# A four-layer graph network on one core: rows gathered by full tiles of edges, with items that point at them

### What is the reference?

```python
h = jnp.maximum(_layernorm(x, axis=-1), 0.0)
x = x + _L0_gnn_ref(h, src, dst, edge_type_8, edge_weight1, L0_gnn_weight, L0_gnn_h_bias, L0_gnn_loop_weight)
h = jnp.maximum(_layernorm(x, axis=-1), 0.0)
x = x + _L1_gnn_ref(h, L1_gnn_weight, edge_weight1, src, dst, edge_type_16)
h = jnp.maximum(_layernorm(x, axis=-1), 0.0)
x = x + _L2_gnn_ref(h, L2_gnn_weight1, L2_gnn_weight2, src, dst)
h = jnp.maximum(_layernorm(x, axis=-1), 0.0)
x = x + _L3_gnn_ref(h, node_type_4, edge_type_8, src, dst, L3_gnn_Wk, ...)

# layers 0 and 1: a message per edge, weighted, summed by destination
m = (proj[etype, edge_src] + h_bias) * attention
agg = jax.ops.segment_sum(m, edge_dst, num_segments=feat.shape[0])
# layer 2: sums over neighbours, from degrees and edges alone
copy_sum = jax.ops.segment_sum(h_src, dst, num_segments=N)
inner_sum = jax.ops.segment_sum(h_src * feat_n[dst], dst, num_segments=N)
# layer 3: attention with a softmax over the edges of a destination
ex = jnp.exp(a - amax[dst])
alpha = ex / denom[dst]
h = jax.ops.segment_sum(m * alpha[:, :, None], dst, num_segments=n)
```

### What was edited?

- A tile of gathered rows is now 128 sorted edges without padding, 806 tiles instead of 832, in a ring of 64 tiles. What TensorE and VectorE go through are items, a window together with a tile that holds edges of it, in 832 places; an item finds its tile by an address in a register, and edges of other windows drop out of its one-hot matrix. Rows and weights are loaded by tile, one load per group, types and destinations by item, into two halves.
- The last two steps gather 6 tiles and none.
- The address of an item's sum in PSUM also serves as the count of cleared blocks that TensorE waits for.
- The counts of a window are evicted and cleared in one ScalarE operation each, instead of four.
- Layer 2 loads its blocks into four buffers of 6 or 7 windows, instead of two of 12 or 13, and its keys are made singly in layer 3's table stage.
- The update and the normalisation of nodes run by halves; layer 3's relation products are made before layer 1's edges; the first rows are staged before the table of windows is made.

The core of the diff:

```diff
+ACC0 = 4
...
+PARTS = ((0, 7), (7, 13), (13, 19), (19, 25))
+HALVES = ((0, 2 * WPB), (2 * WPB, NW))
+RING = 64
+TAIL = EC % 16
...
+        def load_rows(sp, g):
+
+            sp.dma_start(recs[:, bass.ds(g.n * G, G), :], records[bass.ds(g.n * (G * P), G * P), :].rearrange("(j p) r -> p j r", p=P)).then_inc(s_rows[g.half], 16)
+
         def store_table(sp, lay, table, width):
 
             rows = table.rearrange("(w p r) d -> w p (r d)", p=P, r=width // table.shape[1])
             for w in range(NW):
                 sp.wait_ge(lay.taken[w % 2], w // 2 + 1)
                 sp.dma_start(rows[w], piece(w, width)).then_inc(lay.stored[w % 4], 16)
+                if lay is L[0] and w == 16:
+                    sp.wait_ge(s_sorted, 1)
+                    for h in range(2):
+                        load_rows(sp, Group(0, h))
...
-                sp.dma_start(recs[:, bass.ds(g.n * G + k, 1), :].rearrange("p o r -> p (o r)"),
-                             records[bass.ds(starts[k], P), :]).then_inc(s_recs[g.half], 16)
+                sp.dma_start(item_recs[:, g.half * G + k, :], records[bass.ds(starts[k], P), :]).then_inc(s_recs[g.half], 16)
...
-            for n in range(2 * QUADS):
-                g, i = n // 2, n % 2
+            for m in range(4 * QUADS):
+                g, i = m // 4, m % 4
                 if g > 0:
-                    sp.wait_ge(s_block_used, n - 1)
-                cols = (SW, NW - SW)[i] * P
+                    sp.wait_ge(s_block_used, m - 3)
+                half_of = i // 2
+                cols = slice((PARTS[i][0] - half_of * SW) * P, (PARTS[i][1] - half_of * SW) * P)
                 for q in range(min(4, NW - 4 * g)):
-                    sp.dma_start(block_in[i][:, q, 0:cols], counts[2 * (4 * g + q) + i][:, 0:cols]).then_inc(s_block[i], 16)
+                    sp.dma_start(block_in[i][:, q, :], counts[2 * (4 * g + q) + half_of][:, cols]).then_inc(s_block[i], 16)
...
-                for b in range(-(-n_win // 4)):
-                    n = min(4, n_win - 4 * b) * P
-                    last = nc.scalar.activation(to[:, b * BANK:b * BANK + n], bank(b)[:, 0:n], ACT.Copy)
-                last.then_inc(s_counts, 1)
+                nc.scalar.activation(to[:, 0:n_win * P], work[:, 0:n_win * P], ACT.Copy).then_inc(s_counts, 1)
                 act.wait_ge(s_counts, k * NW + w + 1)
-                for b in range(-(-n_win // 4)):
-                    n = min(4, n_win - 4 * b) * P
-                    last = nc.scalar.activation(bank(b)[:, 0:n], zeros[:, 0:n], ACT.Copy)
-                last.then_inc(lay.flushed, 1)
+                nc.scalar.activation(work[:, 0:n_win * P].rearrange("p (s c) -> p s c", c=P), zeros[:, 0:P].unsqueeze(1).broadcast_to([P, n_win, P]), ACT.Copy).then_inc(lay.flushed, acc_at(w + 1) - acc_at(w))
...
-            with pool.Fori(0, TURNS) as it:
-                for h in range(2):
-                    pool.wait_ge(lay.staged, it * 2 + (h + 1))
+            if k == 0:
+                pool.wait_ge(lay.summed, 1)
+            turns = EC // (RING // G * G)
+            with pool.Fori(0, turns) as it:
+                for q in range(RING // G):
+                    pool.wait_ge(lay.staged, it * (RING // G) + (q + 1))
                     pool.sem_inc(pool_held, 1)
-                    for j in range(G):
-                        pool.indirect_dma_start(ring[:, h, j, 0:D], None, table,
-                                                bass.IndirectOffsetOnAxis(stage_row[h][:, j:j + 1], 0)).then_inc(lay.gathered[h], 16)
+                    gather_group(pool, lay, table, q, G)
+            for n in range(turns * (RING // G), -(-EC // G)):
+                pool.wait_ge(lay.staged, n + 1)
+                gather_group(pool, lay, table, n % (RING // G), min(G, EC - n * G))
+
+        def gather_group(pool, lay, table, q, many):
+
+            for j in range(many):
+                at = (q * G + j) * DW
+                pool.indirect_dma_start(ring[:, at:at + D], None, table,
+                                        bass.IndirectOffsetOnAxis(stage_row[q % 2][:, j:j + 1], 0)).then_inc(lay.gathered[q % 2], 16)
...
-                    _, needs = nc.values_load_multi_w_load_instructions(
-                        need[0:1, bass.ds(at, G)], engines=[pe.engine], min_val=1, max_val=NW,
+                    _, offs_ = nc.values_load_multi_w_load_instructions(
+                        acc_off[0:1, bass.ds(at, G)], engines=[pe.engine], min_val=acc_at(0), max_val=acc_at(NW - 1),
...
-                        pe.wait_ge(lay.flushed, needs[j] & 31)
+                        pe.wait_ge(lay.flushed, offs_[j] & 2047)
...
+                    _, slots = nc.values_load_multi_w_load_instructions(
+                        slot_off[0:1, bass.ds(at, G)], engines=[pe.engine], min_val=0, max_val=(RING - 1) * DW,
+                        skip_runtime_bounds_check_because="slots are below RING")
                     pe.wait_ge(s_weighed, it * 2 + (first + h + 1))
                     pe.sem_inc(pe_held, 1)
                     for j in range(G):
-                        last = nc.tensor.matmul(acc[:, bass.ds(offs_[j], DW)], hot[h][:, j, :], ring[:, h, j, :],
+                        last = nc.tensor.matmul(acc[:, bass.ds(offs_[j], DW)], hot[h][:, j, :], ring[:, bass.ds(slots[j], DW)],
...
-                g, i = n // 2, n % 2
+            for m in range(4 * QUADS):
+                g, i = m // 4, m % 4
                 many = min(4, NW - 4 * g)
                 pe.wait_ge(s_block[i], 16 * (g * 4 + many))
                 if i == 0 and g >= 2:
                     pe.wait_ge(s_catT, g - 1)
-                n_win = (SW, NW - SW)[i]
-                for j in range(n_win):
+                if m == 2:
+                    pe.wait_ge(L[2].norm, 2)
+                first, end = PARTS[i]
+                for j in range(first, end):
                     for odd in range(min(2, many)):
                         n_cols = (many + 1 - odd) // 2 * P
-                        last = nc.tensor.matmul(acc[odd * D:(odd + 1) * D, g % 2 * BANK:g % 2 * BANK + n_cols], hd[:, i * SW + j, :], block_in[i][:, odd:many:2, j * P:(j + 1) * P],
-                                                start=(i == 0 and j == 0), stop=(i == 1 and j == n_win - 1))
+                        last = nc.tensor.matmul(acc[odd * D:(odd + 1) * D, g % 2 * BANK:g % 2 * BANK + n_cols], hd[:, j, :], block_in[i][:, odd:many:2, (j - first) * P:(j - first + 1) * P],
+                                                start=(j == 0), stop=(j == NW - 1))
...
+        def keys_dve(dve, steps, piece):
+
+            after = steps.after
+            i = piece // 4
+            if i < 2:
+                at = (first_b, last_b)[i]
+                spans = key[:, 1:COLS + 1].rearrange("p (t c) -> p t c", c=2)
+                if piece % 4 == 0:
+                    after(nc.vector.scalar_tensor_tensor(node, winrow[:, :], float(P), at[:, :], ALU.mult, ALU.add))
+                elif piece % 4 == 1:
+                    after(nc.vector.tensor_scalar(geq[:, :], at[:, :], MAXLOC, None, ALU.is_lt))
+                elif piece % 4 == 2:
+                    after(nc.vector.scalar_tensor_tensor(geq[:, :], at[:, :], 0.0, geq[:, :], ALU.is_ge, ALU.mult))
+                else:
+                    after(nc.vector.scalar_tensor_tensor(spans[:, :, i], node, 1.0, geq[:, :], ALU.add, ALU.mult))
+            elif piece == 8:
+                after(nc.vector.tensor_tensor(geq[:, :], first_b[:, :], last_b[:, :], ALU.is_equal))
+                nc.vector.memset(key[:, 0:1], -1.0)
+                after(nc.vector.memset(key[:, COLS + 1:COLS + 2], -1.0))
+            elif piece == 9:
+                after(nc.vector.scalar_tensor_tensor(last_b[:, :], geq[:, :], 512.0, last_b[:, :], ALU.mult, ALU.add))
+            elif piece == 10:
+                after(nc.vector.tensor_tensor(joined[:, 0:COLS + 1], key[:, 1:COLS + 2], key[:, 0:COLS + 1], ALU.is_equal))
+            elif piece == 11:
+                after(nc.vector.tensor_tensor(ends_f, joined[:, 1:COLS + 1], key[:, 1:COLS + 1], ALU.mult))
+            elif piece == 12:
+                after(nc.vector.tensor_tensor(ends_f, key[:, 1:COLS + 1], ends_f, ALU.subtract))
+                dve.sem_inc(s_keys, 1)
+                after(nc.vector.tensor_scalar(run_breaks, joined[:, 0:COLS], FLAG, -FLAG, ALU.mult, ALU.add))
...
-        def degrees_dve(dve, steps):
+        def degrees_dve(dve, steps, half_n):
 
             after = steps.after
-            dve.wait_ge(s_degrees, NW * NW)
-            after(nc.vector.tensor_reduce(hist[:, 0, :], degp[:, 0:NW, :], AX_X, ALU.add))
-            after(nc.vector.tensor_scalar(hist[:, 0, :], hist[:, 0, :], 1.0, None, ALU.max))
-            dve.sem_inc(s_deg, 1)
-            dve.wait_ge(s_degroot, 2)
-            after(nc.vector.reciprocal(hist[:, 0, :], stat[:, 3, :]))
-            after(nc.vector.reciprocal(hist[:, 1, :], stat[:, 2, :]))
```

(188 more changed lines are left out.)

201 lines of the change are left out of this document (96 added, 105 removed).

### What did one profiled run look like?

The page is one execution under the profiler, slowest core; times in us unless marked ns, Lnnn a source line. Parts: engine busy times, 40 slices in busy tenths (PEclk is TensorE's granted clock), DMA queues, the critical chain, the costliest instruction groups (busy, mean ns, idle before and its releaser), DMA issues.

```text
span 3819.9 us, 92254 instructions
## 1 busy us (share of the span) xinstructions
PE 3037.8 (80%) x31706; PEld 2785.4 (73%) x31710; DVE 2357.0 (62%) x4455; ACT 525.2 (14%) x1865; POOL 2532.3 (66%) x2528
## 2 busy tenths in 40 slices
PE   5888888888886777888787786786888888888875
PEld 3788887888875677888787776454777777777765
DVE  8777777777775677777777676344444444444444
ACT  2111112211112112211111211110000000000000
POOL 1777777777772777777777775005777777777761
PEclk8888989999888889888889887797555555555555
DMA  4322223111115211111111113843222222222230
GB/s 127 47 45 46 47 46 64 43 42 43 43 43 134 62 41 46 45 41 41 41 41 42 49 41 59 340 168 127 71 78 71 76 72 77 71 77 71 78 52 23
DMA packets 248188, 264.51 MB, mean 69 GB/s; under 512 B 176784, under 2 KB 177680, under 8 KB 247872
## 3 DMA queue, kind: packets, MB, share of 16 engines
q0 software_dynamic: 80688, 112.24, 14.9%
q1 hardware_dynamic: 155414, 109.43, 9.4%
q10 hardware_dynamic: 12026, 42.13, 2.8%
HBM read 185.79 MB, written 77.77 MB: 69 GB/s over the span
## 4 chain that ended last, share of the span: by engine, by line
POOL 57%; issue 23%; PE 8%; SPq 4%; DVE 3%; DMA 3%; ACT 1%; POOLq 0%; DVEq 0%; ACTq 0%
POOL kvT L585 35%; POOL scratch L1402 21%; SPq L429 3%; PE acc L731 1%; PE work L692 1%; PE acc L1142 1%; PE acc L701 1%; DMA scratch<-counts 1%; DMA table<-evac 1%; DMA kvT<-table,stage_row 1%; PE work L1160 1%; SPq L425 0%; PE work L628 0%; PE acc L1351 0%; POOL split_sums L1407 0%
## 5 line engine op out<-in xcount | busy, mean ns | idle before, releaser
L585 POOL DMA_INDIRECT kvT<-table,stage_row x1664 | 1678.1, 1008 | 624.9 <-issue 528.8
L692 PE MATMUL work<-scratch 128*128 128x128 bf16 x20800 | 1338.1, 230 | 253.0 <-ACT work L523 155.5
L692 PEld LDWEIGHTS work<-scratch 128*128 128x128 bf16 x20800 | 1298.6, 104 | 291.3 <-issue 290.9
L969 DVE TENSOR_SCALAR scratch<-iotas,stage_f 128x1664 bf16<-128x1664 f16 x1664 | 1039.4, 685 | 222.3 <-PE work L692 215.4
L1402 POOL DMA_INDIRECT scratch<-table,stage_row x832 | 834.6, 1003 | 510.6 <-issue 266.7
L701 PE MATMUL acc<-kvT,scratch 128*128 128x65 f32 x3328 | 506.0, 323 | 159.8 <-DVE kvT L976 136.9
L701 PEld LDWEIGHTS acc<-kvT,scratch 128*128 128x128 f32 x3328 | 490.3, 238 | 177.2 <-issue 177.2
L1351 PE MATMUL acc<-kvT,scratch 128*128 128x68 f32 x1664 | 368.7, 423 | 69.2 <-issue 69.2
L1351 PEld LDWEIGHTS acc<-kvT,scratch 128*128 128x128 f32 x1664 | 358.8, 332 | 78.8 <-issue 78.8
L1308 PE MATMUL work<-q_parts,scratch 128*128 x2496 | 323.2, 232 | 77.5 <-issue 72.8
L1308 PEld LDWEIGHTS work<-q_parts,scratch 128*128 128x128 bf16 x2496 | 259.5, 104 | 149.7 <-issue 93.3
(11 more groups left out here) (261 smaller groups left out, 1341.3 us busy)
## 6 DMA issues: line engine op xcount, KB each, us to landing
kvT<-table,stage_row POOLq DMA_INDIRECT x1664
scratch<-locals_t SPq DMA_DIRECT2D x52, 512.0 KB, 3.8
counts<-digits ACTq DMA_DIRECT2D x25, 832.0 KB
scratch<-counts SPq DMA_DIRECT2D x25, 832.0 KB, 7.7
counts<-digits ACTq DMA_DIRECT2D x25, 768.0 KB
scratch<-counts SPq DMA_DIRECT2D x25, 768.0 KB, 8.9
recs<-records SPq DMA_DIRECT2D x832, 2.0 KB
table<-evac SPq DMA_DIRECT2D x26, 512.0 KB, 2.8
```

Of the source, the lines that this page charges most:

```text
L585: pool.indirect_dma_start(ring[:, h, j, 0:D], None, table, bass.IndirectOffsetOnAxis(stage_row[h][:, j:j + 1], 0)).then_inc(lay.gathered[h ...
L692: last = nc.tensor.matmul(bank(s // 4)[:, s % 4 * P:(s % 4 + 1) * P], wide[(h * G + j) % WIDE][:, s * P:(s + 1) * P], hotb[h][:, j, :], st ...
L969: last = nc.vector.tensor_scalar(wide[(g.half * G + j) % WIDE], iotas[:, :], stage_f[g.half][:, 0, j:j + 1], None, ALU.is_equal)
```

### How long did it take before?

| | |
|---|---|
| median of 3 runs | 3823.82 us |
| profiled execution | 3821.74 us, span 3819.9 us |
| TensorE matmul / VectorE / GpSimd / ScalarE busy | 80% / 62% / 66% / 14% |
| chain that ended last | GpSimd 57%, issue 23%, TensorE 8% |
| of it, gathers L585 / L1402 | 35% / 21% |
| mean granted TensorE clock | 0.756 |
| DMA | 69 GB/s over the span |

### What happened to the run time?

Run time went down by 1.4%.

The changed kernel takes 3770.41 us (median of 4 runs, 3766.83 to 3774.03) against 3823.61 us before: a ratio of 0.9859, 95% interval 0.9842 to 0.9876, 53 us faster. The profiled executions have spans of 3819.9 and 3765.0 us, 54.9 us apart.

What follows compares the result with a forecast made beforehand. GpSimd's gathers were taken to set the pace in the three gathering stages. Gathers 24, start 10, four buffers 10, keys 16 and halves with relation products 11 sum to 71 us, predicting 3752 us, range 3715 to 3790.

Steps and rivals of the forecast that it cites:

- Keys out of the dense layer: Dense layer: keys between 2488.9 and 2511.2 leave TensorE's path for a stage where VectorE has room, 16 us gained.
- Four buffers: Dense layer: loads are nearly back to back, so four buffers give about 2 us per quad, 10 us in all.
- Ahead of the dense layer: Before the dense layer: normalising by halves and the early relation products give 8 us.
- Fewer gathers: Two gathering layers: 806 gathers instead of 832 save 34 us each, 12 of which stay; 24 us for both.
- the give-back: End of each gathering layer: the last two steps keep 32 items for 6 gathers, giving back some 22 of 34 us.
- the pace: Stages that gather rows: GpSimd's gathers set the pace, 1.33 us each, 21.2 us per group of 16, back to back.
- The way to a loss: Gathering steps: register addresses and slot arithmetic outlast the gathers' 21.2 us, giving about 3,910 us; chance of slower 0.04.
- The start: Before the gathers: first group goes early, second is staged in VectorE's first step; about 10 us gained, not 22.
- Between layers 0 and 1: Before layer two: normalising by halves and the early relation products give 3 us.
- Layer 3: Last layer: its 832 gathers stay; no gain counted.
- One operation for the counts: Evicting counts in one operation sits beside the gathers: nothing gained.

### Why was the prediction right, and where steps of it were wrong?

**The main cause.** The kernel went from 3823.6 to 3770.4 us mainly because the dense layer of blocks and the stretch ahead of it became 34.6 us shorter (160.0 to 125.4 us in the traces): VectorE's keys left its path and its blocks come through four buffers, which cost it 15.8 and 16.8 us when each was undone alone. Little of it comes from the gathers that were saved: the two layers that lost 52 gathers became 7.5 us shorter. The forecast was 3752 us in a range of 3715 to 3790: direction and range held, the gain was forecast at 71 us and is 53.

Part of that is luck. The gathers gave 16.5 us less than their term and the stretch between layers 0 and 1 gave 6 less, while 8 us came from layer 3, which had no term. Without these 8 us the time would have been about 3778 us, still in the range but nearer to its end.

**Keys out of the dense layer: right.** Forecast 16 us. With the keys alone put back into it the dense layer took 15.8 us more and the kernel 3792.8 us, while the table stage of layer 3 that had taken them over kept its 67 us. The agreement is closer than the reading behind it. The 22.3 us of the old chain that the forecast pointed at hold 14.5 us of keys (2491.2 to 2505.7 us), with copies ahead of them and a normalisation behind; and the keys as put back have three operations, 2.7 us, that they did not have before.

**Four buffers: right in kind, too small.** The forecast read the loads as almost back to back, 2 us for each quad (a step of four destination windows) and 10 us in all. With two buffers alone put back a quad took 19.9 us instead of 16.6, the dense layer 16.8 us more. With two halves in turn, a load starts only when a half is used up, and the chain shows an issue of about 1.3 us and a load of 10 to 11.6 us behind each use of about 8 us. With four buffers a use in the chain takes 2.8 us and a load of half the size 10.6 to 12.7 us, and four of them still fit into the 16.6 us of a quad, so they overlap one another. The room that the forecast did not see was in the DMA: its share was 0.84 with two buffers and is 1.04 with four, 331 and 401 GB/s, so more buffers of this kind have little left to gain; that was not tried. The two parts, 15.8 and 16.8 us, add up to more than the 26.0 us that the layer gained from before to after, since each was undone alone; that the two forecasts, 16 and 10, add up to just 26 is therefore luck too.

**Ahead of the dense layer: right.** Normalising by halves, with the relation products made earlier, was put at 8 us; the first matmul comes 12.7 us after the last sum instead of 21.3, 8.6 us gained. Of these some 3.8 us are the relation products, which stood in the old chain from 2395.9 to 2399.8 us. This is read from the two traces; no run undid it.

**Fewer gathers: the give-back right, the pace wrong.** The forecast was that the 26 gathers saved in each layer are worth 34 us, and that the last two steps, 32 items (a window with a tile of its edges each) for 6 gathers, give 22 us back, since behind gather 800 (50 full groups of 16) two steps of 18 us still run. That is what the traces show: behind gather 800 layer 0 took 57 us before (32 gathers of 1.317 us, then 14.9 us to the last sum) and 46 after, layer 1 58 and 41. With all 832 gathers put back, 70 us more of GpSimd's time, the layers took only 8.6 and 9.6 us more. What failed is the step that took 1.33 us per gather as fixed. From the second group on layer 0's gathers took 1.317 us each before and 1.333 after, so its 784 gathers up to gather 800 lost 13 us, all that its tail had gained; layer 1 went from 1.338 to 1.347 us, 8 us. Layer 0 so lost 1.9 us where 12 were forecast, and layer 1 gained 9.4 of 12. It is no accident of one profile of the changed kernel: up to gather 800 its trace and those of the four kernels made from it have 1.334 to 1.345 us a gather in layer 0 and 1.348 to 1.354 in layer 1, against 1.318 and 1.338 in the one trace of the kernel before. Two reasons were tried: that VectorE's work stands against fewer gathers (with all of them back a gather was busy for 1.017 us, not 0.998), and that the new loads of rows by tile disturb them (loaded twice, 1.016 us). The runs bear out neither, and why the gathers became longer stays open.

**The way to a loss did not come.** The forecast's rival was that a second address from a register for each sum makes the steps of TensorE and VectorE longer than a group's gathers. But behind the first group GpSimd waited only 2.5 us in all of layer 0 for rows to be staged, and VectorE still waited for rows before its weighing, 279.9 us over 102 times.

**The start: right in kind.** 10 us were forecast, because the second group still waits for the items; the first gather comes 13.8 us earlier, the second group waits 5.92 us for its staging, and 7.7 us are left.

**Between layers 0 and 1: wrong.** 3 us were forecast for the normalisation by halves, and 3.1 us were lost. The two halves are ready 14.9 us after the last sum, where one whole took 12.9, and the table behind them is paced by its stores as before. And the first rows of layer 1 are now staged behind the relation products, as the chain of the changed kernel shows:

```profile
1240.35 1.23 DVE evac L985
...
1243.48 1.98 PE work L1194 x16
1245.48 0.69 DVE rel L1203
...
1246.42 0.19 DVE stage_row L1079
...
1247.38 0.94 POOL kvq L617
```

So 5.8 us pass from the end of the table's last eviction to the first gather. Before it was 4.8 us, in which the last store of the table landed, 3.81 us of it. The relation products, worth some 3.8 us where they stood before, therefore cost about 1 us here; the other 2 us are the two halves. This is read from the two traces; no run undid it.

**Layer 3: not forecast.** Taken as unchanged, it gave 8 us: 1.6 in its table, 2.0 in the gathers, 4.5 behind the start of the last gather, whose rows land in 3.7 us instead of 8.7. What sets that landing was not tried.

**One operation for the counts: nothing against it.** It was put at nothing. TensorE's wait for the eviction went from 155.5 to 148.6 us in all, beside the gathers; no run undid it.

### What carries over to other kernels?

When the engine that sets the pace is given less work, ask what the other engines still have to do behind its last piece: here 32 items for 6 gathers kept back most of the gain. Whether it pays to spread the saved gathers over the steps, instead of cutting them off the end, was not tried. A load that may start only when its buffer is used up costs its whole latency each time, however full the queue looks; smaller and more buffers let loads overlap, as here until the DMA was full. A block of work of one engine in the middle of another's path is worth moving into a stage where that engine waits anyway.

### What did the runs show that was not expected?

A gather's busy time on GpSimd is not constant. In the timeline of the kernel before, a gather mostly takes 0.94 us, but 1.35 us here, right behind a cast of VectorE that itself takes 0.60 instead of 0.43 and beside the one-hot operation that follows it (L964):

```profile
732.62 0.60 DVE L973 CAST scratch<-scratch 128x512 f32<-128x512 bf16 x1
733.14 0.67 DVE L964 TENSOR_TENSOR scratch<-iotab,local 128x512 bf16<-128x512 bf16 x1
733.27 1.35 POOL L585 DMA_INDIRECT kvT<-table,stage_row  x1 [0.30 <-issue]
...
736.18 0.94 POOL L585 DMA_INDIRECT kvT<-table,stage_row  x1 [0.30 <-issue]
736.21 0.43 DVE L973 CAST scratch<-scratch 128x512 f32<-128x512 bf16 x1
```

In layer 0 the timelines show 33 gathers of 1.30 to 1.45 us among 816 before and 49 among 790 after. Of these 27 and 32 stand right behind such a cast, and each time the one-hot operation had just begun. Where VectorE went on with a copy instead, 43 times in either kernel, the gather behind the cast took 0.94 us. The Trainium skill, page "SBUF — State Buffer", section "SBUF: two separate sides", says that VectorE and GpSimd share a pair of SBUF ports as an exclusive lock, which in some modes of VectorE keeps GpSimd from writing its descriptors. A gather held back by the one-hot operation would agree with that; which operations hold the pair, these rows do not show. And it explains little of the lengthening: 11 of the 16 more long gathers after the change do not stand behind a cast, and in layer 1, which lost 8 us as well, there are 66 of this length before and 64 after.

The last gather of layer 0 before was busy for 0.94 us and its rows landed 7.82 us after its start; those of the five other gathers of these two layers whose landing is in the chain, other than the last of layer 1 (7.54 us), landed after 2.4 to 2.5 us. The Trainium skill, page "Perfetto Trace Analysis", section "DMA Instruction — SWDGE (GPSIMD)", says that such an instruction's window ends when the descriptors are written, not when the data has moved; the trace agrees.
